# Filter matmuls over two heads, filters placed ahead of the state chain, and reordered joins in an eight-core layer kernel

## The diff under test

The diff does five things. (1) A filter matmul takes one channel of two heads: 64 contiguous window columns as weights and 2 x 24 taps as the moving side, 128 matmuls for 512; the two cross products of each (one head's window with the other's taps) are computed and not used. Evictions come in eight groups of 384 columns for four. (2) ScalarE's window copy writes runs of four words, reading PSUM with a stride of 128, and no longer writes single words 32 apart. (3) All filters are issued before the transition products, interleaved with `uw`, and the results are sent once all eight groups are copied. (4) The value convolution goes ahead of the query projections, and ScalarE copies `m1_next` before it places the blocks, with the placements spread among the window copies. (5) VectorE's sums of the filter paths are cut by token tile and put between the copies of the states; their squares stay behind the chain. Constants follow: FCH = 8, ALL_SUMS = 6 + 3 * TQ, `fir` has room of its own.

```diff
-            return (bank(FIR_BANK[u], 0, P, 0, (1, FB), (FB, NF), (FB * NF, FCH)),
-                    sl(fir, 0, P, u * FCH, (NF * DV, FB), (DV, NF), (1, FCH)))
+            return (bank(FIR_BANK[u], 0, P, 0, (1, FB), (FB, 2 * NF), (2 * FB * NF, FCH)),
+                    sl(fir, 0, P, u * FCH, (2 * NF * DV, FB), (DV, 2 * NF), (1, FCH)))
...
-                act.activation(sl(win, 0, WIN, ct * P * BLK + b * WPB, (1, WPB), (BLK, P)),
-                               bank(WIN_BANK[w % 2], 0, WIN, 0, (P, WPB), (1, P)), ACT.Copy).then_inc(win_kept, 1)
+                act.activation(sl(win, 0, WIN, ct * P * BLK + b * WPB, (BLK, 2), (2 * BLK, DV), (1, WPB)),
+                               bank(WIN_BANK[w % 2], 0, WIN, 0, (DV, 2), (1, DV), (P, WPB)), ACT.Copy).then_inc(win_kept, 1)
...
-            for w in range(10):
+            for w in range(6):
                 keep_win(w)
...
+            act.wait_ge(m1n_mm, 1)
+            act.activation(sl(m1_next, ...), bank(6, ...), ACT.Copy).then_inc(m1n_kept, 1)
             act.wait_ge(u32_done, 1)
             act.wait_ge(made, ZEROS_SET)
             place(0)
-            place(1)
-            place(2)
-            act.wait_ge(m1n_mm, 1)
-            act.activation(sl(m1_next, ...), bank(6, ...), ACT.Copy).then_inc(m1n_kept, 1)
-            place(3)
-            keep_win(10)
-            keep_win(11)
-            keep_win(12)
+            keep_win(6)
+            keep_win(7)
             act.wait_ge(m2n_mm, 1)
             act.activation(sl(u_all, ...), bank(4, ...), ACT.Copy).then_inc(u_all_ready, 1)
-            for w in range(13, NWIN):
+            keep_win(8)
+            place(1)
+            keep_win(9)
+            place(2)
+            keep_win(10)
+            place(3)
+            for w in range(11, 14):
                 keep_win(w)
             load_table(ACT.Silu)
             act.wait_ge(q_conv, 2)
             act.activation(qT, y_q, ACT.Silu).then_inc(q_silu, 1)
+            for w in range(14, NWIN):
+                keep_win(w)
...
-                    for j in range(half * HALF, (half + 1) * HALF):
-                        for h in range(H):
-                            c = h * DV + u * FCH + j
-                            last = pe.matmul(bank(FIR_BANK[u], BLK * h, BLK, j * FB * NF, (1, FB * NF)),
-                                             sl(win, 0, WIN, c * BLK, (1, BLK)), sl(taps, 0, WIN, c * FB * NF, (1, FB * NF)),
+                    if u >= 4:
+                        pe.wait_ge((fir_act, fir_dve)[u % 2], (u - 4) // 2 + 1)
+                    for j in range(FCH):
+                        for ct in range(CT):
+                            d = u * FCH + j
+                            last = pe.matmul(bank(FIR_BANK[u], DV * ct, DV, j * 2 * FB * NF, (1, 2 * FB * NF)),
+                                             sl(win, 0, WIN, (ct * DV + d) * 2 * BLK, (1, 2 * BLK)),
+                                             sl(taps, 0, WIN, (ct * P + d) * FB * NF, (DV * FB * NF, 2), (1, FB * NF)),
                                              start=True, stop=True, skip_group_check=True)
...
             filters(1)
             local_products(0)
             query_norms()
             filters(1)
             local_products(1)
-            pe.wait_ge(u_all_ready, NQ + 2)
             for t in UW_ORDER:
+                filters(1)
+                states_within(t)          # the four uw matmuls of tile t, as before
...
             filters(2)
...
             last.then_inc(chain_mm, 1)
-            filters(4)
...
-            for n in range(3, STEPS):
-                keep_state(n)
+            keep_state(3)
+            keep_state(4)
+            fir_sum(0, False)
+            keep_state(5)
+            fir_sum(0, True)
+            keep_state(6)
+            fir_sum(1, False)
+            keep_state(7)
+            fir_sum(1, True)
             dve.wait_ge(o_mm, OWN_STEPS)
...
-            dve.wait_ge(fir_sent, 16 * TQ * H)
-            sums(0, NF)
+            fir_squares(0)
+            fir_squares(1)
             dve.wait_ge(o_ready, 2)
             sums(DELTA, 1)
-            square_sums(0, NF, by_groups(sq_fir, NF), SQ_FIR)
```

More of the change, by code:

```diff
@@ L51 @@
 WORDS = 53200
-FCH = 16
+FCH = 8
 FGROUPS = DV // FCH
@@ L137, in build @@
         w_in = new(CT * 3 * D)
-        fir = w_in
+        fir = new(2 * FB * NF * DV, B)
+        top[0] = B + 2 * FB * NF * DV
         a32 = new(TH * C2)
@@ L210, in build @@
             sem("sq_ready"), sem("stat_sum"), sem("sqrt_st"), sem("st_mm"), sem("statsT_ready"))
-        SQ_V, SQ_FIR, SQ_O, ALL_SUMS = 1, 2, 3, 9
+        SQ_V, SQ_FIR, SQ_O, ALL_SUMS = 1, 2, 3, 6 + 3 * TQ
         hid_mm, hid_act, lg_mm = sem("hid_mm"), sem("hid_act"), sem("lg_mm")
@@ L287, in send_fir @@
                 queue.dma_start(sl(paths, 0, P, t * PT + h * PH, (1, NF * DV)),
-                                sl(fir, BLK * h + n * t, n, 0, (NF * DV, FB), (1, NF * DV))).then_inc(fir_sent, 16)
+                                sl(fir, BLK * h + n * t, n, h % 2 * NF * DV, (2 * NF * DV, FB), (1, NF * DV))).then_inc(fir_sent, 16)
         def load_w1(queue, p):
@@ L294, in load_w1 @@
                             dr(a["gW1"], (D + p * ROWS * P) * HF, (ROWS * HF, P), (1, ROWS * HF))).then_inc(w1_in[p], 16)
-        FIR_BANK, WIN_BANK = (3, 0, 1, 2), (5, 3)
+        FIR_BANK, WIN_BANK = (3, 0, 1, 2, 3, 0, 1, 2), (5, 3)
         def fir_views(u):
-            return (bank(FIR_BANK[u], 0, P, 0, (1, FB), (FB, NF), (FB * NF, FCH)),
-                    sl(fir, 0, P, u * FCH, (NF * DV, FB), (DV, NF), (1, FCH)))
+            return (bank(FIR_BANK[u], 0, P, 0, (1, FB), (FB, 2 * NF), (2 * FB * NF, FCH)),
+                    sl(fir, 0, P, u * FCH, (2 * NF * DV, FB), (DV, 2 * NF), (1, FCH)))
         def state(n):
@@ L474, in _, with keep_win @@
             act.activation(conv_y(3), bank(PROJ_BANK[3], 0, P, 0, (1, W)), ACT.Copy).then_inc(v_kept, 1)
+            def keep_win(w):
+                ct, b = divmod(w, NWIN // CT)
+                act.wait_ge(win_mm, w + 1)
+                act.activation(sl(win, 0, WIN, ct * P * BLK + b * WPB, (BLK, 2), (2 * BLK, DV), (1, WPB)),
+                               bank(WIN_BANK[w % 2], 0, WIN, 0, (DV, 2), (1, DV), (P, WPB)), ACT.Copy).then_inc(win_kept, 1)
+            act.wait_ge(v_conv_mm, 1)
+            act.activation(conv_dst(3), bank(PROJ_BANK[3], 0, P, 0, (1, W)), ACT.Silu).then_inc(silu_done, 1)
             for n in (4, 5):
@@ L477, in _ @@
                 act.activation(conv_y(n), q_src(n, 0), ACT.Copy, scale=conv_w(n, CONV_K - 1)).then_inc(q_tap, 1)
-            def keep_win(w):
-                ct, b = divmod(w, NWIN // CT)
-                act.wait_ge(win_mm, w + 1)
-                act.activation(sl(win, 0, WIN, ct * P * BLK + b * WPB, (1, WPB), (BLK, P)),
-                               bank(WIN_BANK[w % 2], 0, WIN, 0, (P, WPB), (1, P)), ACT.Copy).then_inc(win_kept, 1)
             for i in range(2):
@@ L488, in _ @@
                 act.activation(k_tok[:, i * 2 * D:(i + 1) * 2 * D], bank(4 + i, 0, P, 0, (1, 2 * D)), ACT.Copy).then_inc(k_kept, 1)
-            act.wait_ge(v_conv_mm, 1)
-            act.activation(conv_dst(3), bank(PROJ_BANK[3], 0, P, 0, (1, W)), ACT.Silu).then_inc(silu_done, 1)
             load_table(ACT.Sqrt)
@@ L499, in place @@
                                ACT.Copy).then_inc(u_all_ready, 1)
+            act.wait_ge(m1n_mm, 1)
+            act.activation(sl(m1_next, 2 * C2, C2, 0, (1, TH * C2)), bank(6, 2 * C2, C2, 0, (1, TH * C2)), ACT.Copy
+                           ).then_inc(m1n_kept, 1)
             act.wait_ge(u32_done, 1)
@@ L503, in _ @@
             place(0)
-            place(1)
-            place(2)
-            act.wait_ge(m1n_mm, 1)
-            act.activation(sl(m1_next, 2 * C2, C2, 0, (1, TH * C2)), bank(6, 2 * C2, C2, 0, (1, TH * C2)), ACT.Copy
-                           ).then_inc(m1n_kept, 1)
-            place(3)
-            keep_win(10)
-            keep_win(11)
-            keep_win(12)
+            keep_win(6)
+            keep_win(7)
             act.wait_ge(m2n_mm, 1)
@@ L533, in keep_fir @@
                 act.activation(dst, src, ACT.Copy).then_inc(fir_act, 1)
+            keep_fir(0)
             keep_uw(0)
+            keep_fir(2)
             keep_uw(3)
-            keep_fir(0)
+            keep_fir(4)
+            keep_fir(6)
             act.wait_ge(uw_mm, TW)
             act.activation(sq_v, path(None, VALUE, 1), ACT.Square).then_inc(sq_ready, 1)
+            act.wait_ge(fir_act, FGROUPS // 2)
+            act.wait_ge(fir_dve, FGROUPS // 2)
+            send_fir(act, 1)
             load_table(ACT.Exp)
@@ L547, in _ @@
             act.activation(rq, r2q, ACT.Sqrt).then_inc(rq_rooted, 1)
[L548 to L551, removed]
             act.wait_ge(fir_sent, 16 * TQ * H)
@@ L734, in _ @@
             last.then_inc(next_mm, 1)
+            pe.wait_ge(made, DIAGS)
+            pe.wait_ge(v_kept, 1)
+            for k in range(CONV_K):
```

(56 more changed lines are left out.)

## The computation

```python
q, k, v = silu(dwconv(hs @ Wq, conv_q)), silu(dwconv(hs @ Wk, conv_k)), silu(dwconv(hs @ Wv, conv_v))   # 4 taps
o_d = delta_rule_chunkwise(q, k, v, beta)            # T = inv(I - A); u = T @ v; w = T @ kb; then a scan over chunks
paths = stack([dwconv(v, fir_s), dwconv(v, fir_m), dwconv(v, fir_l), o_d, v])   # 3, 15 and 64 taps; 4 heads x 64 channels
stats = concat([mean, mean_square, mean_abs, norm] of every path over its 64 channels)
logits = gelu(concat([hs, stats]) @ gW1 + gb1) @ gW2 + gb2
o = einsum(softmax_mix(logits), paths)               # then a norm per head, @ Wo, residual, layer norm
```

## Where the time went without the edit

| | |
|---|---|
| median of 3 runs | 192.21 us (189.21 to 193.38) |
| profiled execution, own time | 189.47 us |
| profiled execution, span of the slowest core | 187.7 us (8 cores: 183.8 to 187.7) |
| granted TensorE clock, mean of each core | 0.817 to 0.860 |
| busy TensorE matmul / weight load | 155.3 us (83%) / 123.8 us (66%) |
| busy VectorE / ScalarE / GpSimd | 76.9 / 77.4 / 53.6 us |
| chain that ended last | PE 71%, ACT 11%, issue 7%, DVE 7%, DMA 3% |

### Profiler output for the unedited kernel

One profiled execution on the slowest core, in us unless ns is written; L12 is line 12 of the kernel. 1 busy time (PEld: TensorE's weight loads), 2 busy tenths in 40 slices (PEclk: granted clock), 3 DMA queues, 4 the chain that ended last, 5 costly groups with the idle time before them and its releaser, 6 DMA issues.

```text
span 187.7 us, 4542 instructions; the slowest of 8 cores (183.8 to 187.7 us)
## 1 busy us (share of the span) xinstructions
PE 155.3 (83%) x2008; PEld 123.8 (66%) x2008; DVE 76.9 (41%) x196; ACT 77.4 (41%) x132; POOL 53.6 (29%) x51
## 2 busy tenths in 40 slices
PE   7999994947629669963999989995886999989990
PEld 6378553836517369952887768973453699989980
DVE  0197888305303002253301690845625422324343
ACT  3163239334094870581012209642227557116340
POOL 4040898949999980000000300000002000000000
PEclk9996699555585555897555999999999999999997
DMA  5999999997056000000288999940000000000001
GB/s 125 274 314 321 300 196 211 237 342 289 6 199 250 3 0 3 0 7 3 54 226 250 263 282 307 319 155 0 0 0 5 0 0 0 5 0 0 3 0 56
DMA packets 9986, 23.49 MB, mean 125 GB/s; under 512 B 1549, under 2 KB 7758, under 8 KB 9166
## 3 DMA queue, kind: packets, MB, share of 16 engines
q1 hardware_dynamic: 8574, 22.01, 40.2%
q10 hardware_dynamic: 1392, 1.18, 2.6%
HBM read 22.14 MB, written 0.26 MB: 119 GB/s over the span
## 4 chain that ended last, share of the span: by engine, by line
PE 71%; ACT 11%; issue 7%; DVE 7%; DMA 3%; DVEq 0%
PE psum L1115 6%; PE psum L688 6%; PE psum L1166 6%; PE psum L1093 5%; PE psum L765 5%; ACT arena L483 4%; PE psum L965 3%; PE psum L786 3%; PE psum L882 3%; PE psum L1174 3%; DMA arena<-in_Wk_dram 3%; ACT L443 2%; PE psum L951 2%; PE psum L1038 2%; PE psum L677 2%
## 5 line engine op out<-in xcount | busy, mean ns | idle before, releaser
L399 POOL TENSOR_TENSOR arena<-arena 128x512 f32<-128x512 f32 x35 | 43.8, 1276 | 9.4 <-DMA arena<-in_gW_dram 8.4
L483 ACT ACTIVATE arena<-psum 80x512 f32<-80x512 f32 x16 | 15.6, 1057 | 16.5 <-PE psum L765 16.5
L765 PE MATMUL psum<-arena 128*80 128x128 f32 x64 | 14.8, 395 | 3.6 <-ACT arena L483 3.3
L443 ACT ACT_TABLE_LOAD x12 | 15.4, 1283 | 2.5 <-issue 2.3
L765 PEld LDWEIGHTS psum<-arena 128*80 128x80 f32 x64 | 9.8, 169 | 7.4 <-ACT arena L483 5.4
L1093 PE MATMUL psum<-arena 128*128 128x512 f32 (+1 forms) x32 | 11.9, 515 | 1.4 <-ACT arena L601 1.4
L677 PE MATMUL psum<-arena 128*128 128x256 f32 x40 | 11.3, 434 | 1.2 <-DVE arena L1180 1.2
L1115 PE MATMUL psum<-arena 128*128 128x128 f32 (+1 forms) x104 | 12.2, 276 | 0.0
L1115 PEld LDWEIGHTS psum<-arena 128*128 128x128 f32 (+1 forms) x104 | 11.8, 192 | 0.3 <-ACT arena L633 0.3
L688 PE MATMUL psum<-arena 128*128 128x512 f32 (+1 forms) x24 | 11.4, 619 | 0.4 <-DMA arena<-in_Wk_dram 0.4
L430 POOL TENSOR_TENSOR arena<-arena 128x512 f32<-128x512 f32 x1 | 1.3, 1271 | 36.6 <-PE psum L1075 36.6
(11 more groups left out here) (198 smaller groups left out, 273.7 us busy)
## 6 DMA issues: line engine op xcount, KB each, us to landing
arena<-in_gW_dram SPq DMA_DIRECT2D x5, 2048.0 KB, 14.3
arena<-in_taps_dram SPq DMA_DIRECT2D x2, 960.0 KB, 28.6
arena<-in_ctxT_dram SPq DMA_DIRECT2D x1, 1601.0 KB, 14.0
arena<-in_ctx_dram SPq DMA_DIRECT2D x1, 1536.0 KB
arena<-in_wgT_dram SPq DMA_DIRECT2D x1, 768.0 KB, 15.5
arena<-in_wuT_dram SPq DMA_DIRECT2D x1, 768.0 KB, 17.5
arena<-in_wdT_dram SPq DMA_DIRECT2D x1, 768.0 KB, 19.1
arena<-in_xT_dram SPq DMA_DIRECT2D x2, 256.0 KB, 4.6
```

Of the source, the lines that this page charges most:

```text
L399: pool.tensor_tensor(y, x, sl(w1_raw, 0, P, r0 + (n + i) * HF, (1, HF)), ALU.add).then_inc(w1_add, 1)
L443: act.activation(scratch[:, i:i + 1], scratch[:, 0:1], function)
L483: act.activation(sl(win, 0, WIN, ct * P * BLK + b * WPB, (1, WPB), (BLK, P)), bank(WIN_BANK[w % 2], 0, WIN, 0, (P, WPB), (1, P)), ACT.Copy ...
L765: last = pe.transpose(bank(WIN_BANK[w % 2], 0, WIN, i * P, (1, P)), sl(vT, 0, P, ct * W + first, (1, WIN)), ident)
```

## On the chip

New time over old: 1.0293, so slower.

The changed kernel is slower: 195.81 us median (194.48 to 197.42) against 191.96 us (189.21 to 193.38), ratio 1.0293 with a 95% interval of 1.0212 to 1.0373. The forecast was 181.8 us. In some executions the cores of one die run longer at a lower granted clock, and the ratios, the times given under the experiments and one row of the last table leave these out, which is why 1.0293 is not the quotient of the two medians.

A forecast was written before the change was run, and what follows sets the result against it. Kernel bound by one order of work on TensorE, fed by ScalarE's window copies before 68 us and slowed by a half-speed clock in two stretches. 2.5 + 4.5 + 0.9 + 2.5 = 10.4 us off 192.2 gave 181.8, range 176.5 to 188.

The forecast's parts named there:

- Before 68 us, 2.5 us are won: Chain of waits before 68 us: copying `m1_next` ahead of the placements starts the last join about 2.5 us earlier.
- The streamed columns per strip stay what they were, so the filter matmuls' own time remains: Filters behind the states' first terms: streamed columns per strip unchanged, so the matmuls' own 3.3 us remain.
- The issue gaps go: Filters, 83.2 to 90.3 us: two issue gaps (3.8 us) and part of the 1.4 us gap before go: 4.5 us.
- The clock may hold into the chain, worth 2.5 us: States' chain, 14.5 us at 0.50 clock: without gaps before it, full clock saves up to 6 us, taken as 2.5.
- Of the statistics only 0.9 us comes through: Statistics: moving two sums off VectorE's tail looks like 3.3 us, but TensorE is busy until 111.9, leaving 0.9 us.
- The way to the other side: Two-head matmuls cost more ahead of the chain; sums awaiting filters' DMA delay states 1 us each; near 193 us; slower: 0.06.

## Review

### Why the prediction was wrong

**The main cause.** Between the start of the filters and the start of the chain of states, two-head filter matmuls were interleaved with the four groups of uw matmuls. In that combination TensorE was busy without a gap and yet ran at 0.50 of its clock, on all eight cores, from 66 us at the latest to the end of the filters. The stretch took 30.2 us (mean of the cores) for 24.3 before. With the four uw groups put in a row and everything else kept, the clock rose to 1.00 during them and the stretch took 20.6 us (mean of four cores; 22.3 on all eight where the work for tau was moved too); with the matmuls alone put back to one head it took 20.7 us, the interleaving kept. One-head matmuls with uw in a row, the kernel before, raise it too. Either edit ends the loss, so neither the form nor the order is the cause by itself. Why this mix does not raise the clock, no run told. The Trainium skill, page "TensorE: Matmul & The Clock Gate", section "Why this matters for your kernels", advises keeping TensorE busy continuously to get the full clock; this case disagrees for such a mix, as four stretches in a row with 4.00 us busy of 4.00 were granted 0.50.

**The second cause.** ScalarE issued its four filter DMAs ahead of the work for tau (table loads, an exponential and a logarithm), and VectorE works on tau ahead of the second state copy. TensorE waited 3.54 us there on the slowest core. With that work moved ahead of the sends the chain took 10.7 us for 13.7, and the one run that compares took 1.009 of the kernel before for 1.029 (191.30 us against 189.64). Half of those 3.0 us is the wait itself (2.9 to 1.4 us on the mean of the cores); the rest goes with the clock, which was at 0.50 for 5.5 us of the chain and not for 10.4. The prediction had no term for this wait. With both repairs (uw in a row, tau first) and two-head matmuls kept, the time was 183.68 us, ratio 0.967 (0.9542 to 0.9798) to the kernel before: the plan was worth having, and its order undid it.

**"Before 68 us, 2.5 us are won": right.** The filters start 3.1 us earlier on the mean of the cores, and 3.3 to 4.3 us earlier in all six experiments. The prediction had it from the copy of `m1_next` put first and from shorter window copies. That copy starts 6.2 us earlier on the mean of the cores, more than twice what reaches the filters, and a window copy takes 0.60 us for 1.06. No run took the two apart. Nor did the clock stay at half, as the prediction assumed for the transposes: between 40 us and the filters it was at 1.00 for 3.4 to 13.7 us after and for 0 to 4.5 before, so part of the gain may be the clock's. The Trainium skill, page "SBUF — State Buffer", section "Door 1: The DMA port swizzle", in its note on cachelines, says that accesses which stay in one 16-byte line run at full bandwidth. The trace agrees: with runs of four words the same copy was 1.8 times as fast, although its reads from PSUM became strided.

**"The streamed columns per strip stay what they were, so the filter matmuls' own time remains": wrong, and the step that failed first.** Before, 24 columns of a matmul stood side by side on four strips; now 48 stand on two, half of them crossings of one head with the other's taps that nobody reads. The columns per strip double. Thirty-two channels took 1.95 us at half clock for 1.07 before, and 0.97 us at full clock (six groups in 5.80 us) for 0.64. The prediction held the matmuls' own time constant at 3.3 us and so priced the two-head form at nothing. It also took the count to fall to a quarter; it fell to half.

**"The issue gaps go": right, and it is what the two-head form is worth.** None stood among the filters after, on any core. With uw in a row and tau first, going back to one head brought gaps of 2.20, 2.30 and 1.13 us back on the slowest core, the clock fell to 0.50 behind the first, and the one run that compares took 186.65 us for 183.68. On the mean of the cores 2.1 us of the loss lie in the stretch of the filters and 2.3 in the chain, which then ran at 0.50 for 11.0 us and not for 3.4. So in this pair two heads win although they stream twice as much.

**"The clock may hold into the chain, worth 2.5 us": wrong in sign.** It argued from gaps alone: take them away and the clock is kept. But before, the clock was at 0.50 where the filters began; after, it was so within 1.6 us of their start, and nothing in the new order raised it. Within the chain it was at 0.50 for 10.4 us, and for 8.0 before. In the kernel before, the rise to 1.00 came while the sixteen uw matmuls ran in a row, and the change broke up just that row. The rows to look at were those in which the clock rose, and not only those in which it fell.

**"Of the statistics only 0.9 us comes through": right in its mechanism.** TensorE's gate products and fill lasted 7.1 us behind the last output step, as before, and now end the wait; from the last state step to the turned statistics it took 8.9 us for 10.3, 1.4 us less.

**The way to the other side.** The prediction named the dearer two-head matmuls at half clock, with a time near 193, but joined them to a delay by the DMA landing in front of VectorE's sums. That delay did not come: on no core did a sum wait for the landing. The wait that came was on ScalarE's issuing of the same DMAs. The chance of 0.06 for a slower kernel was small for a change that broke up the stretch in which the clock rose just before the chain.

### What to carry to other kernels

Find the row in which the granted clock rises and ask what the change does to the work running there; busy TensorE did not suffice here. Where small matmuls on side-by-side strips are merged, count columns for each strip, not instructions; then weigh them against the issue gaps that fewer instructions take away. When a DMA issue is moved forward on a compute engine's queue, list what stands behind it and who needs that next.

### What the runs showed of the hardware that was not expected

- TensorE was busy 4.00 of 4.00 us in four stretches in a row at a granted clock of 0.50 (72 to 88 us), with filter matmuls of 80x64 by 48 and uw matmuls of 128x128 by 128 in turn. With the filters at 80x32 by 24 in the same places it rose to 1.00 by 76 us on the core shown.
- Four DMA issues with 768-byte rows kept ScalarE's queue for 4.0 us on the slowest core (0.6 to 1.6 us each; 3.1 to 4.0 on the eight), and the table load that stands behind them started at 94.50, when the last had been issued.
- Between 60 and 92 us, with 512 filter records, every core had one to three issue gaps among the filters or right behind them (1.1 to 3.0 us). With 256 records no core of four kernels had one. What the gaps are was not tried.
